# Interleaving the high and low halves of split weights in one buffer

**Trace summary.** How to read it: one execution, slowest core, us unless ns; L and a number is a source line. 1 busy time by engine, 2 the same in 40 slices (tenths; PEclk the granted TensorE clock), 3 DMA queues, 4 the chain that set the end, 5 groups by cost and what they waited for, 6 DMA issues and landing times.

```text
span 4152.2 us, 33748 instructions; the slowest of 8 cores (4131.0 to 4152.2 us)
## 1 busy us (share of the span) xinstructions
PE 3087.0 (74%) x10424; PEld 1175.6 (28%) x10610; DVE 741.2 (18%) x1123; ACT 506.1 (12%) x729; POOL 254.5 (6%) x312
## 2 busy tenths in 40 slices
PE   4657769889799798455576667787678877687875
PEld 1512223323233233112222223332223322233321
DVE  1112221121121211222110013210132200232001
ACT  0000024234134143000000001000010000010000
POOL 0000000000000000022223320000000000000000
PEclk8568879999999899777789998999989999899998
DMA  3130000010010010236646752323323233233232
GB/s 109 62 105 0 0 27 6 4 44 6 3 45 6 18 30 5 76 68 138 135 88 145 150 122 72 68 58 67 80 70 67 59 67 68 52 81 68 57 69 53
DMA packets 709233, 254.07 MB, mean 61 GB/s; under 512 B 610034, under 2 KB 683762, under 8 KB 708034
## 3 DMA queue, kind: packets, MB, share of 16 engines
q1 hardware_dynamic: 537122, 177.73, 17.5%
q10 hardware_dynamic: 152064, 42.01, 4.4%
q0 software_dynamic: 19872, 32.18, 3.7%
HBM read 177.49 MB, written 50.33 MB: 55 GB/s over the span
## 4 chain that ended last, share of the span: by engine, by line
PE 41%; SPq 28%; issue 8%; DMA 7%; DVE 7%; ACTq 5%; ACT 2%; POOL 0%; DVEq 0%; POOLq 0%
PE psU L594 11%; SPq L789 8%; SPq L784 7%; SPq L732 6%; SPq L737 6%; DMA w2h<-w2f 5%; PE ps L339 3%; PE psY L626 3%; PE ps L564 3%; PE ps L567 3%; ACTq L768 3%; ACTq L772 2%; PE ps L560 2%; PE ps L278 2%; PE psL L931 1%
## 5 line engine op out<-in xcount | busy, mean ns | idle before, releaser
L594 PE MATMUL psU<-et,kvtok 128*65 128x512 f32 x1024 | 523.1, 598 | 2.6
L580 ACT ACTIVATE et<-ps,Ubias 128x512 f32<-128x512 f32 x512 | 351.9, 687 | 643.7 <-PE psU L594 431.7
L1011 ACT ACTIVATE hgf<-htmp,b1s 128x512 f32<-128x512 f32 x128 | 92.3, 721 | 1759.0 <-DVE htmp L1005 1522.6
L1081 PE MATMUL ps<-hphi,w2h 128*128 128x512 bf16 x500 | 193.9, 388 | 146.8 <-DMA w2l<-w2ld 96.9
L1081 PE MATMUL psY<-hphi,w2h 128*128 128x512 bf16 x504 | 193.3, 384 | 109.9 <-DMA w2l<-w2ld 69.2
L978 PE MATMUL ps<-z1s,w1h 128*128 128x512 bf16 x496 | 199.5, 402 | 65.3 <-DMA w1l<-w1ld 32.6
L978 PE MATMUL psY<-z1s,w1h 128*128 128x512 bf16 x505 | 206.8, 410 | 36.5 <-DVE u_bc L969 11.3
L983 PE MATMUL psY<-z1s,w1h 128*128 128x512 bf16 x499 | 205.4, 412 | 7.7 <-DVE u_bc L969 4.0
L445 DVE RECIPROCAL rcp<-psU 1x512 f32<-1x512 f32 x32 | 107.4, 3355 | 573.3 <-PE psU L594 573.3
L983 PE MATMUL ps<-z1s,w1h 128*128 128x512 bf16 x500 | 201.4, 403 | 5.7 <-POOL w1l L757 3.9
L988 PE MATMUL psY<-z1s,w1l 128*128 128x512 bf16 x500 | 204.1, 408 | 0.7
(11 more groups left out here) (172 smaller groups left out, 3056.8 us busy)
## 6 DMA issues: line engine op xcount, KB each, us to landing
w1h<-w1hd SPq DMA_DIRECT2D x768, 32.0 KB, 1.9
w1l<-w1ld SPq DMA_DIRECT2D x768, 32.0 KB, 1.9
w2h<-w2hd SPq DMA_DIRECT2D x768, 32.0 KB, 1.8
w2l<-w2ld SPq DMA_DIRECT2D x768, 32.0 KB, 1.9
w1f<-w1p SPq DMA_DIRECT2D x256, 64.0 KB, 2.3
w2f<-w2p SPq DMA_DIRECT2D x256, 64.0 KB, 2.8
xTs<-xT SPq DMA_DIRECT2D x8, 1024.0 KB
wst<-wq SPq DMA_DIRECT2D x16, 512.0 KB, 5.4
```

What stands on the lines that cost most here:

```text
L580: P.op("scalar", lambda e, kc=kc, par=par, h=h: e.activation(out=et[:, par * 512:(par + 1) * 512], in_=psA[par][:], func=AF.Exp, bias=Ubia ...
L594: P.op("tensor", lambda e, kc=kc, par=par, h=h: e.matmul(psU[h % 2][:], kvtok[:, kc * 65:(kc + 1) * 65], et[:, par * 512:(par + 1) * 512], ...
L1081: P.op("tensor", lambda e, d=d, k=k, s4w=s4w, hc=hc, st=st: e.matmul(psP[d % 4][:], w2h[:, s4w * 512 + k * 128: s4w * 512 + (k + 1) * 128] ...
```

**Starting point.**

| | before |
|---|---|
| time, median of 2 runs | 4377.27 us (4357.67 to 4396.88) |
| the profiled execution's own time | 4153.79 us |
| its span (core 4, the slowest of 8) | 4152.2 us |
| TensorE matmuls busy | 3087.0 us (74%) |
| GpSimd busy | 254.5 us (6%) |
| chain that ended last: TensorE / SyncE's queue | 41% / 28% |
| loads of the stored halves, four tensors | 768 each, 32.0 KB, 1.8 to 1.9 us to landing |
| loads of float32 weights, two tensors | 256 each, 64.0 KB, 2.3 and 2.8 us to landing |
| stores of the halves, four tensors | 256 each, 32.0 KB, 1.9 to 2.4 us to landing |

**Computes.**

```python
x = layernorm(x + attention(x))                 # x: 8 x 2048 x 1024, float32
# feed-forward, W1: 4096 x 1024, W2: 1024 x 4096
h   = einsum('bsd,hd->bsh', x, W1) + scale * einsum('bsd,bhd->bsh', x, m1) + b1
h   = gelu(h)
out = einsum('bsh,oh->bso', h, W2) + scale * einsum('bsh,boh->bso', h, m2) + b2
x = layernorm(x + out)
# m1, m2: outer products of a few rows of x, of rank 4
```

**Patch.** The high and low halves of a 128-column tile lie side by side in one buffer (`whl1`, `whl2`) and in one DRAM tensor (`w1sd`, `w2sd`), 256 columns together. A tile is stored and loaded by one DMA of 64 KB where there were two of 32 KB. In block 0 the cast and the subtraction of a chunk become 8 of each, those of a group 4 of each, one per tile. The matmuls read the same values at new offsets.

```diff
@@ plan_w1, blocks 1 to 3 @@
                     P.op("sync", lambda e, hc=hc, c=c, s4=s4: e.dma_start(
-                        out=w1h[:, s4 * DC * 128 + c * 128: s4 * DC * 128 + (c + 1) * 128],
-                        in_=w1hd[hc, c * 128:(c + 1) * 128, :]),
+                        out=whl1[:, s4 * DC * 256 + c * 256: s4 * DC * 256 + (c + 1) * 256],
+                        in_=w1sd[hc, c * 128:(c + 1) * 128, :]),
                         waits=[(cT, w1_free[s4]), (sST[s4], sST_tot[0][s4])],
-                        inc=sW1[s4], inc_k=16)
-                    P.op("sync", lambda e, hc=hc, c=c, s4=s4: e.dma_start(
-                        out=w1l[:, s4 * DC * 128 + c * 128: s4 * DC * 128 + (c + 1) * 128],
-                        in_=w1ld[hc, c * 128:(c + 1) * 128, :]),
                         inc=sW1[s4], inc_k=16)
@@ plan_w1, block 0 @@
-            P.op("gpsimd", lambda e, s=s, s4=s4: e.dma_start(
-                out=w1h[:, s4 * DC * 128:(s4 + 1) * DC * 128],
-                in_=w1f[:, s * DC * 128:(s + 1) * DC * 128]),
-                waits=[(sW1[s], dS_w1[(tb, hc)]), (cT, w1_free[s4]),
-                       (sST[s4], st1_done.get(s4, 0))],
-                inc=sW1C[s % 2], inc_k=16)
+            for c in range(DC):
+                P.op("gpsimd", lambda e, s=s, s4=s4, c=c: e.dma_start(
+                    out=whl1[:, s4 * DC * 256 + c * 256: s4 * DC * 256 + c * 256 + 128],
+                    in_=w1f[:, s * DC * 128 + c * 128: s * DC * 128 + (c + 1) * 128]),
+                    waits=[(sW1[s], dS_w1[(tb, hc)]), (cT, w1_free[s4]),
+                           (sST[s4], st1_done.get(s4, 0))],
+                    inc=sW1C[s % 2], inc_k=16)
...
-            P.op("gpsimd", lambda e, s=s, s4=s4: e.tensor_sub(
-                w1l[:, s4 * DC * 128:(s4 + 1) * DC * 128],
-                w1f[:, s * DC * 128:(s + 1) * DC * 128],
-                w1h[:, s4 * DC * 128:(s4 + 1) * DC * 128]),
-                waits=[(sW1C[s % 2], dS_w1c[(tb, hc)]), (cT, w1_free[s4])], inc=cG)
+            for c in range(DC):
+                P.op("gpsimd", lambda e, s=s, s4=s4, c=c: e.tensor_sub(
+                    whl1[:, s4 * DC * 256 + c * 256 + 128: s4 * DC * 256 + (c + 1) * 256],
+                    w1f[:, s * DC * 128 + c * 128: s * DC * 128 + (c + 1) * 128],
+                    whl1[:, s4 * DC * 256 + c * 256: s4 * DC * 256 + c * 256 + 128]),
+                    waits=[(sW1C[s % 2], dS_w1c[(tb, hc)]), (cT, w1_free[s4])], inc=cG)
@@ plan_w1_store @@
                 P.op("scalar", lambda e, hc=hc, c=c, s4=s4: e.dma_start(
-                    out=w1hd[hc, c * 128:(c + 1) * 128, :],
-                    in_=w1h[:, s4 * DC * 128 + c * 128: s4 * DC * 128 + (c + 1) * 128]),
+                    out=w1sd[hc, c * 128:(c + 1) * 128, :],
+                    in_=whl1[:, s4 * DC * 256 + c * 256: s4 * DC * 256 + (c + 1) * 256]),
                     waits=[(cG, cGv)], inc=sST[s4], inc_k=16)
-                P.op("scalar", lambda e, hc=hc, c=c, s4=s4: e.dma_start(
-                    out=w1ld[hc, c * 128:(c + 1) * 128, :],
-                    in_=w1l[:, s4 * DC * 128 + c * 128: s4 * DC * 128 + (c + 1) * 128]),
-                    inc=sST[s4], inc_k=16)
```

More of the change, by code:

```diff
@@ L104, in build_nc @@
     z1d = nc.dram_tensor("z1d", [D, T], F32, kind="Internal").ap()
[L105 to L108, removed]
+    w1sd = nc.dram_tensor("w1sd", [HCN, D, 256], BF16, kind="Internal").ap()
+    w2sd = nc.dram_tensor("w2sd", [DC, FF, 256], BF16, kind="Internal").ap()
     es = ExitStack()
@@ L654, in build_nc @@
         w1f = es_ffn.enter_context(nc.sbuf_tensor("w1f", [128, 3 * DC * 128], F32, side="right"))
-        w1h = es_ffn.enter_context(nc.sbuf_tensor("w1h", [128, 4 * DC * 128], BF16, side="right"))
-        w1l = es_ffn.enter_context(nc.sbuf_tensor("w1l", [128, 4 * DC * 128], BF16, side="right"))
+        whl1 = es_ffn.enter_context(nc.sbuf_tensor("whl1", [128, 4 * DC * 256], BF16, side="right"))
         w2f = es_ffn.enter_context(nc.sbuf_tensor("w2f", [128, 3 * 4 * 128], F32, side="right"))
-        w2h = es_ffn.enter_context(nc.sbuf_tensor("w2h", [128, 4 * 4 * 128], BF16, side="right"))
-        w2l = es_ffn.enter_context(nc.sbuf_tensor("w2l", [128, 4 * 4 * 128], BF16, side="right"))
+        whl2 = es_ffn.enter_context(nc.sbuf_tensor("whl2", [128, 4 * 4 * 256], BF16, side="right"))
         r2 = es_ffn.enter_context(nc.sbuf_tensor("r2", [128, DC * 512], F32, side="right"))
@@ L784, in plan_w2 @@
                     P.op("sync", lambda e, d=d, g=g, k=k, s4=s4: e.dma_start(
-                        out=w2h[:, s4 * 512 + k * 128: s4 * 512 + (k + 1) * 128],
-                        in_=w2hd[d, (g * 4 + k) * 128:(g * 4 + k + 1) * 128, :]),
+                        out=whl2[:, s4 * 1024 + k * 256: s4 * 1024 + (k + 1) * 256],
+                        in_=w2sd[d, (g * 4 + k) * 128:(g * 4 + k + 1) * 128, :]),
                         waits=[(cT, w2_free[s4]), (sSU[s4], sSU_tot[0][s4])],
[L788 to L791, removed]
                         inc=sW2[s4], inc_k=16)
@@ L801, in plan_w2 @@
             dS_w2[(tb, d, g)] = sW2[s].n
[L802 to L807, removed]
-            dS_w2c[(tb, d, g)] = sW2C[s % 2].n
[L809 to L813, removed]
+            for k in range(4):
+                P.op("gpsimd", lambda e, s=s, s4=s4, k=k: e.dma_start(
+                    out=whl2[:, s4 * 1024 + k * 256: s4 * 1024 + k * 256 + 128],
+                    in_=w2f[:, s * 512 + k * 128: s * 512 + (k + 1) * 128]),
+                    waits=[(sW2[s], dS_w2[(tb, d, g)]), (cT, w2_free[s4]),
+                           (sSU[s4], st2_done.get(s4, 0))],
+                    inc=sW2C[s % 2], inc_k=16)
+            dS_w2c[(tb, d, g)] = sW2C[s % 2].n
+            for k in range(4):
+                P.op("gpsimd", lambda e, s=s, s4=s4, k=k: e.tensor_sub(
+                    whl2[:, s4 * 1024 + k * 256 + 128: s4 * 1024 + (k + 1) * 256],
+                    w2f[:, s * 512 + k * 128: s * 512 + (k + 1) * 128],
+                    whl2[:, s4 * 1024 + k * 256: s4 * 1024 + k * 256 + 128]),
+                    waits=[(sW2C[s % 2], dS_w2c[(tb, d, g)]), (cT, w2_free[s4])], inc=cG)
             cG_w2[tb * 64 + d * 8 + g] = cG.n
@@ L821, in plan_w2_store @@
                 P.op("scalar", lambda e, d=d, g=g, k=k, s4=s4: e.dma_start(
-                    out=w2hd[d, (g * 4 + k) * 128:(g * 4 + k + 1) * 128, :],
-                    in_=w2h[:, s4 * 512 + k * 128: s4 * 512 + (k + 1) * 128]),
+                    out=w2sd[d, (g * 4 + k) * 128:(g * 4 + k + 1) * 128, :],
+                    in_=whl2[:, s4 * 1024 + k * 256: s4 * 1024 + (k + 1) * 256]),
                     waits=[(cG, cGv)], inc=sSU[s4], inc_k=16)
[L825 to L828, removed]
             st2_done[s4] = sSU[s4].n
@@ L979, in build_nc @@
                         psP[s4][:],
-                        w1h[:, s4 * DC * 128 + c * 128: s4 * DC * 128 + (c + 1) * 128],
+                        whl1[:, s4 * DC * 256 + c * 256: s4 * DC * 256 + c * 256 + 128],
                         z1s[:, c * 512:(c + 1) * 512],
@@ L989, in build_nc @@
                         psP[s4][:],
-                        w1l[:, s4 * DC * 128 + c * 128: s4 * DC * 128 + (c + 1) * 128],
+                        whl1[:, s4 * DC * 256 + c * 256 + 128: s4 * DC * 256 + (c + 1) * 256],
                         z1s[:, c * 512:(c + 1) * 512],
@@ L1082, in build_nc @@
                             psP[d % 4][:],
-                            w2h[:, s4w * 512 + k * 128: s4w * 512 + (k + 1) * 128],
+                            whl2[:, s4w * 1024 + k * 256: s4w * 1024 + k * 256 + 128],
                             hphi[:, hc * 512:(hc + 1) * 512],
@@ L1092, in build_nc @@
                             psP[d % 4][:],
-                            w2l[:, s4w * 512 + k * 128: s4w * 512 + (k + 1) * 128],
+                            whl2[:, s4w * 1024 + k * 256 + 128: s4w * 1024 + (k + 1) * 256],
                             hphi[:, hc * 512:(hc + 1) * 512],
```

**Outcome.** Run time went down by 2.2%.

| | before | after |
|---|---|---|
| median of the timed runs | 4335.17 us (10 runs) | 4098.33 us (11 runs) |
| ratio of after to before | | 0.9776, 95% interval 0.9709 to 0.9844 |
| span of the profiled execution, slowest core | 4152.2 us | 4085.7 us |
| span of core 0 | 4131.0 us | 4038.5 us |

The kernel is 2.2% faster; that it is faster is clear of the noise, that it is so by more than 2% is not. On the 4377.27 us that the forecast started from, the ratio gives 4,279 us.

The account below looks back on a forecast made before the run. SyncE's load issuing was taken to bound the last three blocks and GpSimd's serial chain the first. A 250 us gain less a 195 us loss gave -55 us, so 4,320 us from 4,377.27, range 4,180 to 4,430 us.

Parts of the forecast that it names:

- most likely within 2%: Whole kernel: chances given were faster by over 2% 0.37, within 2% 0.43, slower by over 2% 0.20.
- SyncE's issues set blocks 1 to 3: Feed-forward, last three token blocks: 3,072 loads issued 0.475 us apart take 1,459 of about 1,690 us while TensorE waits.
- The same issue price for twice the bytes: SyncE's weight loads: if 64 KB issues cost the same, first-product chunks need 3.8 us instead of 7.6, second-product groups 1.9.
- The strongest way to the other side: SyncE's issuing costs go with bytes: only the 195 us loss remains, about 4,570 us; slower by over 2% had 0.20.
- The gain of 250 us: Last three blocks: 199 us of TensorE load waits removed, plus an estimated 50 us from shorter stalls and steadier clock.
- The loss of 195 us in block 0: First block, GpSimd's split: more issues and subtractions in series cost +144 us in the second product, about +50 in the first.
- the first product's 50 us: Block 0, GpSimd: a chunk goes from 9.8 to 11.0 us, +1.2 to +2 us times 32, about +50 us.
- the second's 144: Block 0, GpSimd: a second-product group goes from 4.45 to 6.7 us, +2.25 us times 64, +144 us.
- the wait for stores: Block 0, first product: 86.8/21 = 4.1 us of each old 9.8 us chunk, removed by half the store issues.
- The sum: Whole kernel: -250 us gain and about 195 us loss make -55 us, nearly cancelling, as one block pays for three.

**Why the direction was right and both halves came out larger.**

The prediction was faster by 1.3% (4,320 us from 4,377.27), most likely within 2%; measured was faster by 2.2%, interval 1.6 to 2.9%, so that the line of 2% lies inside the interval. The main cause of the outcome is the number of DMA issues on SyncE's queue in blocks 1 to 3, the last three of the four token blocks, which load the stored halves. Halving it took SyncE off the path and saved 311 us on core 0, and block 0, in which GpSimd makes the halves, gave 217 us of it back.

**SyncE's issues set blocks 1 to 3: right, and shown.** The forecast took the queue's 3,072 issues as the limit of these blocks. Before, they lay 0.474 us apart, which makes 1,456 us of the 1,695 us. With the issues halved by pairing tiles, in the old layout and with rows of 256 bytes, the three blocks took 1,384 us, the same as after the change, and the whole kernel 3,854.3 us against 4,195.6. With the new layout and the issues doubled again by loading half a tile each, they took 2,124 us. The Trainium skill, DMA: Bandwidth & Descriptors, section "Issuing engines are not separate DMA queues", calls the sequencer's time to start a DMA "usually small relative to the DMA itself". Here one start took 0.43 us of about 1.9 us to landing; it was not hidden, because one queue issued them back to back.

**The same issue price for twice the bytes: right.** A load of 64 KB took 0.43 us to issue, as one of 32 KB did. The strongest way to the other side that was named, a price by bytes with a time of about 4,570 us, is thereby out. The same page of the Trainium skill, section "Specifications", gives 512 bytes as the least transfer for line rate, by which the longer rows would have helped. The paired loads, with rows of 256 bytes, got the whole gain, so no effect of row length shows in this kernel's time.

**The gain of 250 us: the term that was mis-sized.** I took back the waits for loads that one trace showed (199 us, its three largest rows) and added 50 us for shorter stalls and a steadier clock. Measured were 311 us: 69 us in each second product (244 to 175) and 34 in each first one (261 to about 227). On core 0 TensorE's waits for loads, counted in full, were 172 us in the second product and 58 us in the first over three blocks. Most of the other 81 us stood in the trace as busy time: over the six windows of these products it fell from 1,185 to 1,125 us. In the second product of block 1 it fell from 187.28 to 175.00 us at a granted clock of 0.99 and 1.00, though matmuls started 0.216 us apart (median) in both. A matmul is shown with 0.38 us, and at each of the 54 waits of this stage the next one no longer overlaps its end; by an estimate from these numbers that is 54 times 0.16, about 9 of the 12 us. In the first product the busy time fell from 207.98 to 198.50 us as the granted clock rose from 0.91 to 0.93. The time of the second product could have been reckoned without any wait: 64 groups (512 columns of W2 each) at 8 issues of 0.474 us are 243 us, the 244 us that the second product took.

**The loss of 195 us in block 0: nearly right in size, for more issues and subtractions in series.** It came out at 217 us, the first product's 50 us as 62 and the second's 144 as 157. For a group of the second product the forecast was 2.3 us of issues, 2.7 of waiting for the cast and 1.7 of subtractions, 6.7 us in all; measured were 2.19, 2.97 and 1.58, 6.71 us from start to start. The 13 us between 144 and 157 lie in the base: the group before took 4.23 us on core 0 and not 4.45. What the forecast did not have is that the new layout costs something by itself: with one cast and one subtraction per group in the new layout, 5.76 us remained, since the joined cast landed after 3.84 us in place of 2.53. In the first product the new chunk was put at 11.0 us and took 355/32 = 11.1; the old one was put at 9.8 and took 293/32 = 9.2, as the wait for stores was read too long (4.1 us over the last 21 casts, part of it a wait for TensorE; 2.9 us over the whole stage). That half as many stores remove this wait was right: after the change it was 0.2 us in all, and with one cast and one subtraction the first product ran in 232 us, below the 293 of before.

**The sum.** Gain and loss were each short, by 61 and 22 us, and the difference of two large terms came out at -92.5 us on core 0 where -55 was forecast. That the two errors partly cancel is luck. The range of such a sum has to come from its terms, not from its small result.

**What to carry to other kernels.**

Where a queue issues without pause, count its issues and multiply by the distance of their starts; if that product is the stage's time, cut the number of issues, and see first whether one DMA can cover more tiles of the layout that is there. A layout changed for the sake of the loads is also paid for by whoever writes it: here block 0, with the tile-wise split on GpSimd, gave back 217 us of the 311 us gained, and paired loads in the old layout had the gain alone. Waits read from a trace can fall short of what a paced queue costs: here they were 230 of 311 us, as each stop also ended the overlap of pipelined matmuls, which the trace counts as busy time.

**What the runs showed of the hardware that was not expected.**

An issue on SyncE's queue took 0.43 us for 128 rows of 256 or of 512 bytes, 0.47 us for 256 rows of 256 bytes, and 0.60 us for 64 rows of 512 bytes: half the partitions cost more, not less. Why is open; no run here takes it apart.

A cast of a group on GpSimd's queue with four pieces of 256 bytes in each row landed 1.3 us later than one without the split, at the same bytes (3.84 against 2.53 us behind the issue).

The two windows of core 0 for block 0's second product, before and after:

```profile
2145.00:2424.00 279.00, 195.84 (x786) 75.81 (x784) 6.21 (x9) 0.00 (x0) 109.66 (x132) 0.95 0.70 148
2206.00:2642.00 436.00, 261.78 (x786) 89.50 (x784) 5.93 (x8) 0.00 (x0) 236.48 (x516) 0.77 0.50 95
```

TensorE's granted clock (the mean of its two levels, 1.2 GHz as 0.5 and 2.4 GHz as 1) in block 0's second product fell from 0.95 to 0.77 as its groups came 6.71 us apart and no longer 4.23, with the engine idle in between; in the next stage, the first product of block 1, it was back at 0.93. In the profiled execution after the change the slowest core, core 2, entered the feed-forward part at 1,855 us and core 0 at 1,810 us, on the same instructions. So the slowest core's span shows 66.5 us of gain where core 0 shows 92.5.
